# One order of instructions exchanged for another on all engines of a fused Mamba-2, FFN and attention kernel

## The edit

Every engine keeps its instructions and their operands, and most of the lists are put in another order: the prologue, the body of the loop, group 7 with the first two FFN tiles, and two places in the experts. Waits that stood once ahead of a list (for the constants' load, for two memsets, for the stores of the rows) now stand at the uses in group 0; the experts' loads wait for the stored pieces and the finished sum one by one. VectorE's queue no longer waits in front of a level that the DMA adds.

```diff
@@ Codes.add @@
+        if p >= self.by_vector:
+            return
         dve.wait_ge(self.left_ok, m + 1)
@@ SyncE @@
+                if g == 0:
+                    sp.wait_ge(rows_st, 16 * (1 + 2 * OT))      (in load_dab and load_exc)
             def load_expert(f):
+                sp.wait_ge(add_done, OT * GROUPS)
+                stored_pieces(PIECES)
             sp.dma_start(masks[:], ins["masks"]).then_inc(masks_ld, 16)
+            load_conv(1, 0)
...
-            sp.wait_ge(rows_st, 16 * (1 + 2 * OT))
...
             load_dab(0, 0)
-            load_exc(0, 0)
-            load_gate(0, 0)
-            load_conv(1, 0)
-            load_conv(1, 1)
             load_exc(0, 1)
             load_dab(0, 1)
+            load_exc(0, 0)
+            load_conv(1, 1)
+            load_dab(1, 0)
             load_conv(1, 2)
-            load_dab(1, 0)
@@ SyncE, loop @@
                 load_gate(i, 1)
+                load_exc(i + 1, 1)
+                load_down(i, 1)
+                load_gate(i + 1, 0)
+                load_exc(i + 1, 0)
+                load_down(i, 0)
                 load_conv(i + 2, 2)
+                load_dab(i + 2, 0)
                 load_conv(i + 2, 1)
-                load_exc(i + 1, 0)
-                load_gate(i + 1, 0)
-                load_down(i, 1)
-                load_down(i, 0)
-                load_exc(i + 1, 1)
-                load_dab(i + 2, 0)
@@ GpSimd, loop @@
                 code_adds(at, at + 1)
+                code_adds(at + 3, at + 4)
                 square(i - 1)
                 sum_squares(i - 1)
...
                 inverse_root(i - 1)
-                code_adds(at + 2, at + 3)
-                code_adds(at + 3, at + 7)
-                decay_state(i)
-                code_adds(at + 7, at + 13)
+                code_adds(at + 10, at + 11)
+                code_adds(at + 11, at + 12)
                 add_z(i, 0)
+                code_adds(at + 12, at + 13)
                 add_z(i, 1)
@@ VectorE, prologue @@
             step_sizes()
-            dve.wait_ge(kept.const_ld, 48)
...
             tap(0, 3, 2)
-            scan(0, 0)
             tap(0, 3, 3)
             tap(0, 4, 1)
             tap(0, 4, 2)
-            code_adds(3, 4)
-            code_adds(4, 5)
+            tap(0, 4, 3)
+            scan(0, 0)
             tap(0, 5, 1)
             tap(0, 5, 2)
-            tap(0, 4, 3)
+            scan(0, 1)
             tap(0, 5, 3)
-            scan(0, 1)
@@ VectorE, loop @@
                 code_adds(at + 1, at + 2)
+                variance(i - 1)
+                gated(i - 1)
                 code_adds(at + 2, at + 3)
+                code_adds(at + 3, at + 4)
                 tap(i + 1, 0, 1)
                 weigh_x(i, 1)
                 tap(i + 1, 0, 2)
-                variance(i - 1)
                 tap(i + 1, 0, 3)
-                gated(i - 1)
...
                 decay_z(i, 1)
-                tap(i + 1, 3, 2)
-                tap(i + 1, 4, 1)
-                tap(i + 1, 3, 3)
                 tap(i + 1, 4, 2)
                 tap(i + 1, 4, 3)
-                add_out(i - 1, 1)
-                code_adds(at + 11, at + 12)
+                add_y(i, 1)
+                scan(i + 1, 0)
                 tap(i + 1, 5, 1)
                 tap(i + 1, 5, 2)
+                code_adds(at + 11, at + 12)
                 tap(i + 1, 5, 3)
+                add_out(i - 1, 1)
+                code_adds(at + 12, at + 13)
                 scan(i + 1, 1)
-                code_adds(at + 12, at + 13)
@@ TensorE, loop @@
                 gate_pair(i - 1, 1)
+                squares(i - 1)
                 convolved(i + 1, 0)
                 turn_x(i, 1)
-                squares(i - 1)
+                turn_b(i, 0)
                 convolved(i + 1, 1)
-                turn_x(i, 2)
-                turn_b(i, 0)
-                convolved(i + 1, 2)
                 turn_b(i, 1)
                 to_state(i, 0)
+                project(i - 1, 0)
+                turn_x(i, 2)
+                turn_b(i, 2)
                 to_state(i, 1)
-                turn_b(i, 2)
-                project(i - 1, 0)
+                convolved(i + 1, 2)
+                inter(i, 0)
                 convolved(i + 1, 3)
-                inter(i, 0)
                 turn_b(i, 3)
                 turn_x(i, 3)
                 to_state(i, 2)
                 intra(i, 0)
                 convolved(i + 1, 4)
+                inter(i, 1)
+                convolved(i + 1, 5)
                 intra(i, 1)
-                inter(i, 1)
                 project(i - 1, 1)
-                convolved(i + 1, 5)
                 gate_pair(i, 0)
                 turn_x(i + 1, 0)
@@ TensorE, group 7 @@
             gate_pair(6, 1)
+            squares(6)
             turn_x(7, 1)
+            turn_b(7, 0)
+            turn_b(7, 1)
             gate_pair(7, 0)
-            squares(6)
             turn_x(7, 2)
-            turn_b(7, 0)
-            project(6, 0)
-            turn_b(7, 1)
             to_state(7, 0)
-            turn_weight("g", 0)
             to_state(7, 1)
             turn_b(7, 2)
+            project(6, 0)
+            gate_pair(7, 1)
...
```

More of the change, by code:

```diff
@@ L1284, in _ @@
                 code_adds(at + 9, at + 10)
[L1285 removed]
+                tap(i + 1, 3, 1)
+                next_state(i)
+                tap(i + 1, 3, 2)
+                add_y(i, 0)
+                tap(i + 1, 3, 3)
                 mix(i, 1)
                 code_adds(at + 10, at + 11)
[L1288 to L1289 removed]
                 weigh_x(i, 3)
[L1291 to L1293 removed]
+                add_out(i - 1, 0)
@@ L1305, in _ @@
+                code_adds(at + 12, at + 13)
                 scan(i + 1, 1)
-                code_adds(at + 12, at + 13)
-            code_adds(96, 98)
             weigh_x(7, 0)
+            code_adds(98, 99)
             weigh_x(7, 1)
-            code_adds(98, 99)
+            variance(6)
+            code_adds(99, 100)
+            code_adds(100, 101)
             gated(6)
-            code_adds(99, 100)
-            variance(6)
-            code_adds(100, 101)
             code_adds(101, 102)
+            code_adds(102, 103)
@@ L1316, in _ @@
             scale_late()
-            add_out(6, 0)
+            code_adds(103, 104)
+            code_adds(104, 105)
             weigh_x(7, 2)
             mix(7, 0)
-            code_adds(102, 103)
-            code_adds(103, 105)
-            next_state(7)
+            decay_z(7, 0)
+            add_out(6, 0)
             code_adds(105, 106)
-            add_out(6, 1)
-            decay_z(7, 0)
+            mix(7, 1)
+            late_adds(0, 1)
             weigh_x(7, 3)
             add_y(7, 0)
-            mix(7, 1)
+            next_state(7)
@@ L1343, in _ @@
             variance(7)
-            late_adds(4, 6)
+            late_adds(3, 4)
+            late_adds(4, 5)
+            hidden(0)
+            late_adds(5, 6)
+            add_out(7, 0)
             low_weight("d", 1)
-            add_out(7, 0)
-            late_adds(6, 8)
+            late_adds(6, 7)
+            late_adds(7, 8)
             low_weight("g", 2)
             code_adds(111, 112)
+            low(0)
+            late_adds(8, 9)
             add_out(7, 1)
+            hidden(1)
             low_weight("u", 2)
-            low(0)
-            hidden(1)
-            late_adds(8, 10)
             low_weight("d", 2)
-            late_adds(10, 12)
+            late_adds(9, 10)
+            late_adds(10, 11)
+            late_adds(11, 12)
+            late_adds(12, 13)
             low(1)
-            late_adds(12, 14)
+            late_adds(13, 14)
             for f in range(EARLY, NF):
@@ L1532, in _ @@
             codes.load(act, 1, piece_of(ins["w123"], 1))
-            act.wait_ge(kept.const_ld, 48)
             code_counts(0, 1)
             evacuate(0, 0)
+            code_left(0, 1)
+            code_counts(1, 2)
             evacuate(0, 1)
[L1537 to L1540, removed]
+            code_left(1, 2)
+            code_counts(2, 3)
+            code_left(2, 3)
             evacuate(0, 2)
             decays()
-            code_left(2, 3)
+            code_counts(3, 4)
+            code_counts(4, 5)
+            evacuate(0, 3)
             code_left(3, 4)
-            evacuate(0, 3)
             code_left(4, 5)
@@ L1594, in _ @@
             code_counts(97, 98)
-            code_left(96, 98)
             evacuate(7, 5)
             silu_conv(7, 0)
+            code_left(96, 97)
+            code_left(97, 98)
             code_counts(98, 99)
             code_counts(99, 100)
+            skip(7, 0)
+            code_counts(100, 101)
             code_left(98, 99)
+            silu_conv(7, 1)
+            code_left(99, 100)
             silu_gate(6, 0)
-            code_counts(100, 101)
-            code_left(99, 100)
-            silu_conv(7, 1)
+            code_counts(101, 102)
@@ L1628, in _ @@
+            silu_gate(7, 1)
+            late_lefts(0, 1)
```

(51 more changed lines are left out.)

196 lines of the change are left out of this document (96 added, 100 removed).

## The program it belongs to

```python
def _L0_attn_ref(...):                       # H=64 heads of P=64, N=128, G=8 groups, I=4096, D_MODEL=512
    proj = einsum('bld,pd->blp', hidden_states, in_proj_w)
    gate, hbc, dt = proj[..., :I], proj[..., I:I + CONV_DIM], proj[..., -H:]
    conv = conv_bias + sum_k pad(hbc)[:, k:k + L, :] * conv_weight[:, k]      # K = 4 taps
    x, Bm, Cm = split(silu(conv))
    dt_p = softplus(dt + dt_bias); dA = exp(dt_p * -exp(A_log))
    # scan over tokens: state = state * dA_t + (dt_p x)_t B_t ; y_t = state C_t
    y = ys + x * D
    var = mean(yg * yg, -1)                  # over the 512 channels of each of the 8 groups
    yn = yg * rsqrt(var + EPS) * norm_weight * silu(gate)
    return einsum('bli,di->bld', yn, out_proj_w)

def _L0_ffn_ref(x, w1, w2, w3):              # D=512, H=1376
    dq1, dq2, dq3 = (nf4_quant_dequant(w) for w in (w1, w2, w3))   # 16-level code, scaled per block of 64
    return (silu(x @ dq1.T) * (x @ dq2.T)) @ dq3.T

x = x + _L0_attn_ref(layernorm(x), ...) * silu(_L0_ffn_ref(layernorm(x), ...))
x = x + _L1_attn_ref(layernorm(x), ...) * silu(_L1_ffn_ref(layernorm(x), ...))   # attention over 16 channels; 16 experts, top 2
```

## Where the time went without the edit

| | before |
|---|---|
| timed runs, us | 551.67, 551.39, 554.79; median 551.67 |
| span of the profiled execution, its slowest core (4) | 552.7 us |
| spans of the 8 cores | 527.4 to 552.7 us |
| busy PE / DVE / ACT / POOL | 478.9 / 420.4 / 363.2 / 194.9 us |
| share of PE / DVE / ACT / POOL | 87% / 76% / 66% / 35% |
| granted TensorE clock, mean of core 4 | 0.955 |
| DMA | 101.70 MB, mean 184 GB/s |

### Its profile

How to read it: one execution, slowest core, us unless ns; L and a number is a source line. 1 busy time by engine, 2 the same in 40 slices (tenths; PEclk the granted TensorE clock), 3 DMA queues, 4 the chain that set the end, 5 groups by cost and what they waited for, 6 DMA issues and landing times.

```text
span 552.7 us, 6871 instructions; the slowest of 8 cores (527.4 to 552.7 us)
## 1 busy us (share of the span) xinstructions
PE 478.9 (87%) x2192; PEld 316.5 (57%) x2192; DVE 420.4 (76%) x594; ACT 363.2 (66%) x513; POOL 194.9 (35%) x168
## 2 busy tenths in 40 slices
PE   4785678999899999999999999799986996985895
PEld 3442234744655564674574574358474795875884
DVE  3666669895998899889999986997867852646543
ACT  2464957784786788689579676779994843661211
POOL 2200043342505604511571452164544006965000
PEclk9977989899999999999999999899988998995999
DMA  6926586699699999997799999679985588800001
GB/s 168 331 73 112 197 176 136 128 202 234 140 203 278 198 244 279 186 278 235 139 236 188 268 197 285 179 147 218 365 184 135 156 245 297 282 0 1 1 1 38
DMA packets 38082, 101.70 MB, mean 184 GB/s; under 512 B 5904, under 2 KB 11664, under 8 KB 36640
## 3 DMA queue, kind: packets, MB, share of 16 engines
q1 hardware_dynamic: 28976, 61.92, 40.4%
q0 software_dynamic: 6912, 24.19, 23.1%
q10 hardware_dynamic: 2160, 15.17, 8.0%
HBM read 68.36 MB, written 8.72 MB: 139 GB/s over the span
## 4 chain that ended last, share of the span: by engine, by line
PE 36%; DVE 15%; DMA 15%; ACT 12%; issue 12%; SPq 7%; POOL 2%; ACTq 0%; DVEq 0%; POOLq 0%
PE m_p_in L1697 16%; DMA q_acc<-q_left 8%; ACT q_count L280 4%; PE m_p_ou L1697 4%; ACT q_left L287 4%; DVE m_cv L939 4%; DMA m_dn<-in_dn 2%; DMA m_dab<-dat 2%; PE m_p_bg L61 2%; PE m_p_turn L61 2%; DVE q_acc L300 2%; PE m_p_in L61 2%; DMA k_raw<-dq_down 2%; PE m_p_st L1883 2%; PE m_p_ou L1883 2%
## 5 line engine op out<-in xcount | busy, mean ns | idle before, releaser
L1697 PE MATMUL m_p_in<-m_xn,m_w 128*128 128x512 f32 (+2 forms) x640 | 225.6, 505 | 20.2 <-DVE m_cv L939 19.3
L1697 PEld LDWEIGHTS m_p_in<-m_xn,m_w 128*128 128x128 f32 x640 | 122.3, 197 | 101.9 <-issue 91.9
L287 ACT ACTIVATE q_left<-q_count 128x1024 f32<-128x1024 int8 (+2 forms) x112 | 111.4, 1019 | 22.7 <-DMA q_acc<-q_left 22.4
L939 DVE SCALAR_TENSOR_TENSOR m_cv<-m_p_in,m_cp,m_cv 128x511 f32<-128x511 f32 (+2 forms) x144 | 97.2, 696 | 25.9 <-ACT m_cv L1400 20.0
L280 ACT ACTIVATE q_count<-q_w 128x1024 int8<-128x1024 f32 (+2 forms) x112 | 111.0, 1015 | 1.6 <-DMA m_dn<-in_dn 1.6
L306 POOL DMA_DIRECT2D q_acc<-q_left x48 | 43.3, 917 | 134.9 <-DVE q_acc L300 73.0
L1400 ACT ACTIVATE m_cv<-m_p_in,m_cp 128x512 f32<-128x512 f32 (+1 forms) x48 | 35.3, 737 | 47.0 <-PE m_p_in L1697 47.0
L300 DVE TENSOR_TENSOR q_acc<-q_acc,q_left 128x1024 f32<-128x1024 f32 (+2 forms) x48 | 55.2, 1170 | 3.4 <-ACT q_left L287 3.4
L1697 PE MATMUL m_p_ou<-m_ow,m_y 128*128 128x512 f32 x112 | 51.6, 604 | 0.0
L1000 DVE TENSOR_TENSOR_SCAN m_dec<-m_dab,m_eye 128x1024 f32<-128x1024 f32 x16 | 39.2, 2450 | 7.2 <-DMA m_dab<-dat 7.2
L838 POOL TENSOR_TENSOR m_rs<-m_ve,m_half 128x2 f32<-128x2 f32 x8 | 10.3, 1294 | 75.3 <-DVE m_ve L1038 75.3
(11 more groups left out here) (221 smaller groups left out, 757.5 us busy)
## 6 DMA issues: line engine op xcount, KB each, us to landing
m_w<-in_w SPq DMA_DIRECT2D x40, 512.0 KB, 8.1
q_acc<-q_left POOLq DMA_DIRECT2D x30, 512.0 KB, 5.3
m_dab<-dat SPq DMA_DIRECT2D x16, 512.0 KB, 11.8
m_ow<-in_ow SPq DMA_DIRECT2D x14, 512.0 KB, 10.3
q_acc<-q_left POOLq DMA_DIRECT2D x12, 448.0 KB, 8.1
q_w<-in_w ACTq DMA_DIRECT2D x5, 1024.0 KB, 7.9
dq_rows<-q_acc ACTq DMA_DIRECT2D x5, 1024.0 KB, 4.8
k_raw<-dq_rows SPq DMA_DIRECT2D x20, 256.0 KB, 8.4
```

The costliest lines, as they stand in the source:

```text
L287: act.activation(self.slot(self.left, m, self.ring), self.slot(self.count, m, self.counts), ACT.Relu, bias=self.both[self.pair(m)], scale= ...
L939: dve.scalar_tensor_tensor(out=out, in0=bank("conv", g, j)[:, first + begin - d:first + width - d], scalar=kept.cp[:, g, j, TAPS - 1 - d:T ...
L1697: last = pe.matmul(out, stat(k), mov(k), start=(k == 0), stop=(k == KD - 1))
```

## On the chip

The kernel now needs 3.0% less time.

| | before | after |
|---|---|---|
| timed runs, us | 551.39 to 554.79 | 535.16 to 538.28 |
| median, us | 551.67 | 536.45 |
| ratio | 1 | 0.970, 95% interval 0.965 to 0.974 |
| span of the profiled execution's slowest core | 552.7 (core 4) | 535.1 (core 3) |
| spans of the cores | 527.4 to 552.7 | 516.2 to 535.1 |

The kernel is 3.0% faster. TensorE's work did not change; VectorE and GpSimd are busy 15 and 18 us longer with the same instructions. A fourth run of before, made beside the kernel after on the same chip, took 592.59 us and lifts that median to 553.23 us; against the 551.67 us of the table 536.45 us is 0.972, within the interval.

What follows compares the result with a forecast made beforehand. The prediction took TensorE to bound the steady groups, so the gain had to come from the two ends: 6 (start) + 1 (steady groups) + 2 (last group) = 9 us, 551.7 to about 543 us, range 533 to 556.

Steps and rivals of the forecast that it cites:

- The scans wait for the loads of the decays, and taps and banks wait behind them: Before the loop and in its first group: VectorE stood 7.2 us in two scans, TensorE 13.3 us; both waits should nearly go.
- Of the 13.3 us I expect 6 back: Prologue and first group: of TensorE's 13.3 us wait for the taps that free its banks, 6 us should come back.
- The steady groups hold some 4 us and I count 1: Loop in its stride: TensorE busy 43.09 of 44 us; six groups hold some 4 us together, 1 us counted as gain.
- The last group may give 2 us: Last group: single late steps between code steps, and projections moved apart, may give back 2 us of TensorE's 8.56 idle.
- The squares, moved up, will wait for GpSimd, 1 to 3 us in each of seven groups, 21 us at worst: Rival, held less likely: squares ahead of the next convolution wait for GpSimd's sums, about 563 us; chance of slower 0.20.

## Review

### Why the prediction was right, and which terms were too small

**The time.** The forecast was 543 us with a range of 533 to 556, likely faster; the kernel took 536.45 us, 0.970 of before (0.965 to 0.974). The direction and the range held. The sum named 9 us from 551.7; 15.2 us came by the medians 551.67 and 536.45, 16.8 us by the ratio (0.030 times 553.2), and 14.4 us on the mean core.

**The main cause.** TensorE starved ahead of the steady groups and behind them, and in the new order it waits less there, and its clock falls less for it at the start. I measure at marks that both kernels reach, the start of a group's last convolved tile, on the mean of the eight cores and for the same work done. At the last tile of group 2 the mean core is 11.6 us earlier, and from the last tile of group 7 to the end it needs 4.0 us less. Ahead of group 2's tile about 6.8 us of it are idle time of TensorE that went (17.9 to 11.1 us from 30 us on), and about 4.7 us are the same matmuls run faster (93.6 to 88.8 us, at a granted clock of 0.91 and then 0.95). Put back one at a time, in all five lists, the old prologue loses 7.6 us at the mark of group 2, the old group 0 loses 3.2 (1.7 on cores 4 to 7, 4.7 on the others), the old order of the six groups behind it loses 3.5 there (all in group 1) and 2.6 behind group 7's tile, and the old group 7 loses 4.2 us at the end. By whole spans of the mean core the four lose 7.2, 3.8, 5.5 and 3.2 us, 19.7 together against the 14.4 of all: an old part between new neighbours costs some 5 us more than its share. Each of these is one profiled execution, with a noise of 1 to 2 us.

**"The scans wait for the loads of the decays, and taps and banks wait behind them."** Right. On the slowest core of each kernel the wait in the scans fell from 7.2 to 2.1 us, TensorE's for taps from 13.3 to 3.8 us. With only the two scans and SyncE's loads put back, the last tile of group 0 starts 4.9 us later, and VectorE again waits 4.03 us in the scan; 4.0 us of it are left at group 2, and 1.4 at the end. The Trainium skill says in "Perfetto Trace Analysis", Tensor Engine Instruction, that the queues of VectorE, ScalarE and GpSimd are strictly first in, first out; the trace of the kernel before agrees: on core 4 the tap behind the first scan needed only the tap ahead of it and a copy by ScalarE that ended at 46.7 us, and it ran at 51.1, when the scan had had its load.

**"Of the 13.3 us I expect 6 back."** Here the term was too small, and it is the step that failed in size: 11.6 us came back by group 2. As idle time the 6 us were nearly right, with about 6.8 measured; what the sum lacked is the granted clock, which I had read at 0.84 and taken as given, and which is worth the other 4.7 us. A wait of TensorE can also slow what follows. With TensorE's list alone put back in group 0, a tile behind a wait of 2.66 us ran from 70 to 76.5 us at a granted clock of 0.53, near the lower of its two levels (1.2 and 2.4 GHz), and its eight matmuls took 6.74 us in place of 3.6. From 30 to 80 us the clock had been 0.85 on the mean core before and was 0.93 after. The Trainium skill, "TensorE: Matmul & The Clock Gate", says under "What's actually happening" that the clock is gated down when TensorE idles and released by activity; the trace agrees, with those 6.74 us.

**"The steady groups hold some 4 us and I count 1."** That 1 us did not come. From group 2's last tile to group 7's the mean core took 225.6 us after and 224.5 before, a difference within the noise, as two kernels with the same lists there differ by 1.9 us. The 4 us were also worked out too low: 44 us less 43.09 busy, six times, is 5.5 us. Of the five groups before, four kept TensorE of core 4 busy 42.8 to 43.1 us of 43.9 to 45.1 us and the last 44.9 of 49.5. What such a group idles is one wait exchanged for another: 6.6 us for copies of B went, 5.5 us for GpSimd's sums came.

**"The last group may give 2 us."** The direction held and the term was half of the 4.0 us measured, of which about 3.4 are idle time of TensorE. With the old lists of this stretch alone put back it lost 4.2 us, but no run shows that single late steps and projections moved apart are what gave it.

**"The squares, moved up, will wait for GpSimd, 1 to 3 us in each of seven groups, 21 us at worst."** The wait came as described, 0.8 to 2.0 us in five of six groups on core 3 and up to 3.5 us on core 0, 7.0 and 8.4 us in all, and did not decide. What I had left out is what it replaces, the 6.6 us for copies of B, and what the early squares make possible: the transposes of B, which need the bank that the variance reads, now follow the first convolution. With squares and variance put back behind that convolution, and nothing else changed, TensorE waited 28.7 us ahead of those transposes over six groups instead of 8.4 us ahead of the squares, and the kernel took 1.015 of before in place of 0.970.

**What stays open.** 3.6 us of the prologue's 7.6 are not traced to single instructions, and neither are the 4.0 us behind group 7's tile; of the other 4.0 of the prologue the scans' places and the order of the loads are not told apart. The waits that were moved or dropped were not tried by themselves. Group 0 by itself got 8.3 us shorter and group 1 gave 2.8 of it back; with group 0 slow again, group 1 needed 39.6 us in place of 45.4, so the two must be judged together. Group 1's idle 4 us in the new order are not caused by the landings of the accumulating DMAs: with those 56 to 64 times smaller it took 44.8 us in place of 45.1.

### What to carry to other kernels

Judge a reordering by marks that both kernels reach, averaged over the cores, and not by the length of one stretch: here, on four of the cores, a stretch that lost 6.8 us had cost 1.7 us one group later, because the next stretch waited less. In an in-order list, put an instruction that waits for a DMA behind all the work that others wait for, and issue its load ahead of the loads that nobody needs yet. Lists of several engines fit together as a set: TensorE's list of group 0 put back alone cost 7.5 us, all five together 1.7 to 4.7, and moving two steps of the loop's body cost the kernel 4.6%. And when TensorE's waits are priced, read its granted clock beside them: here 4.7 of the first 11.6 us were the same matmuls run faster.

### What the runs showed of the hardware

Behind a wait of 1.8 us a tile ran slow. TensorE's timeline of core 3 in the kernel after, where eight matmuls took 5.37 us behind the wait and 3.60 in the next tile:

```profile
230.32 5.37 PE L1736 MATMUL m_p_in<-m_xn,m_w 128*128 128x512 f32 x8 [1.78 <-ACT m_sg L1456]
...
236.07 3.60 PE L1736 MATMUL m_p_in<-m_xn,m_w 128*128 128x512 f32 x8
```

The granted clock from 230 to 236 us was 0.72 there, and 1.00 from 235 to 240. So the wait and the slow tile behind it took 3.6 us together. Not every wait of that length does this: in group 1 on core 4 of the same kernel TensorE waited 1.51 and 2.23 us, and the eight matmuls behind the second took 3.68 us at a granted clock of 1.00.

VectorE and GpSimd took longer in the new order, with the same instructions: GpSimd's add of `zs` took up to 3.13 us on every core of the kernel after, and before at most 1.60 to 2.86 us, by core; VectorE's scan took 2.83 us against 2.46 on the mean core. The Trainium skill says in "SBUF — State Buffer", "SBUF: two separate sides", that a VectorE instruction with two SBUF inputs and a GpSimd instruction that reads SBUF take turns on a shared port pair, one blocking the other; the trace agrees: in a steady group on core 4 of the kernel after a scan that began 0.41 us behind an add of 1.59 us took 3.33 us in place of 2.28, and the 1.18 us that the add still had to run would make it 3.46.
